# Routing each batch row to its experts inside the attention segment before the expert stage, with pages that run on across batch rows, and bias sums behind or in the tile loop

## The chip, the cores and the metric

One core of one Trainium2 chip runs the whole program in one launch. The metric is the device time of one execution in microseconds (us), less is better. The engines are TensorE (PE in the rows, its weight loads PEld), VectorE (DVE), ScalarE (ACT), GpSimd (POOL) and SyncE (SP); ACT, POOL and SP also issue DMAs ("ACTq" and the like are their queues).

## The reference, cut to what matters

The input is x of 4 batch rows × 512 tokens × 128 features. Twelve sublayers follow each other, each as `x = layernorm(x + sublayer(x))`: attention over the tokens, attention over a context of 77 tokens and a feed-forward part, four times. The feed-forward parts of layers 1, 2 and 3 are mixtures of experts, and the change is about these:

```python
# layer 1: 8 experts with 512 hidden units, the best one is taken
probs = softmax(x @ Wr + br); gate = max(probs); idx = argmax(probs)
y = gate * (relu(x @ W1[idx] + b1[idx]) @ W2[idx] + b2[idx])
# layer 2: 16 experts with 512 hidden units, the best 2, relu
# layer 3: 31 experts with 128 hidden units, the best 3, gelu, plus a shared expert and x:
y = shared(x) + sum_over_the_3_best(gate_e * expert_e(x)) + x
```

## The kernel before

A token's row is 128 floats, so a tile of 128 tokens × 128 features fills the 128 partitions; a batch row is 4 such tiles (QT = 4), all tokens are G = 16. The state `xt` stays on the chip. The program is a row of stages with a barrier of all engines between them (L105–115).

**Attention segments.** `segment(Plan(...))` runs several sublayers for the four batch rows interleaved. There are three: the first ends ahead of the experts of layer 1 (L2524), the second ahead of those of layer 2 (L2537), the third holds one attention over the context ahead of those of layer 3 (L2549). The class `Plan` writes the order of each engine's work by hand-made costs: `light` and `attend` put a task of a job (`q_split`, `post_a`, `back`, `root` ...) at a planned time, `needs` names what must stand ahead of it, `length` its assumed duration, and `count` draws up one list for each engine. At the end of a sublayer of batch row u, DVE takes bn_stats and bn_aggr (L1475), POOL computes the inverse root of the variance by six small operations (task `root`, L1698–1708), DVE scales the row into `xt`, PE transposes it (L957) and ACT copies the result into `xT[:, u]` (L1461). That copy is a row's last work in a segment.

**Expert stages.** `routed_experts` (L1774–2256) is a stage of its own after each segment, for 8, 16 and 31 experts with top 1, 2 and 3. All of it begins behind the barrier.

1. Routing, for all 16 token tiles at once: PE computes the logits (L1902, L1905); DVE subtracts the maximum, ACT takes the exponential, DVE normalises and picks the top experts (L2054–2108); PE counts with matmuls how many earlier tokens chose the same expert (L1917–1925); DVE turns this into a slot of a DRAM array `sorted` (L2110–2142), in which each expert's tokens stand together in tiles of 128. ACT has copied `xt` into rows of 130 floats (L2004): 128 features, the gate, and the number of the token.
2. POOL sends the rows off by indirect DMAs of 128 rows (L2249), 16 × top of them: 16, 32 and 48.
3. Meanwhile DVE works out which expert owns each tile and which lanes of it are valid (`keep_i`, `dump_i`, L2144–2178), PE transposes the gates and multiplies them by the experts' second biases (L1928–1950), and DVE adds this to the residual (L2182).
4. The tile loop, over NT = 16 × top + experts − 1 tiles, 23, 47 and 78 of them (half-empty ones included). SP loads the weights of tile i into one of 5 places (L1882). ACT, in iteration i, issues the load of tile i + 5 into one of 7 places `x_in` (`rows_in`, L2018–2021), copies the transposed tile i + 1 (L2026) and applies the activation to its half of the hidden units of tile i (L2040). PE, in iteration i, transposes tile i + 2 (L1955), does the first matmul of tile i + 1 (`up`, L1965) and the second of tile i (`down_proj`, L1980). DVE applies the other half of the activation (L2205, layers 1 and 2 only), then in `finished(i)` computes the destination of each row from `x_in`, `keep_i` and `dump_i` into `y_slot` (L2191, L2196) and scales the result by the gate (L2193). POOL sends the tile's 128 rows to `by_token` in DRAM by an indirect DMA (L2254). `y_out` and `y_slot` have 5 places, so `finished(i)` waits until the DMA of tile i − 5 has landed.
5. SP loads `by_token` back, DVE adds and normalises (L2215–2240), PE and ACT transpose for the next stage.

`rows_in(n)` overwrites the place of tile n − 7. It waits until PE has transposed that tile and DVE has finished with it:

```python
since(act, t_full, n - X_SLOTS + 1)
since(act, y_ready, n - X_SLOTS + 1)
```

## Time and profile before

| | |
|---|---|
| device time, median of 3 runs | 2512.96 us (2501.08 to 2529.7) |
| the profiled execution's own time | 2522.71 us, span 2520.9 us |
| mean granted clock of TensorE | 0.870 |
| PE busy | 2059.6 us, 82% of the span |
| DVE busy | 1479.7 us, 59% |
| ACT busy | 1162.7 us, 46% |
| POOL busy | 590.5 us, 23% |
| chain that ended last: largest line | POOL `sorted` L2249, 2% of the span |

The busy shares are means over attention segments, in which PE is nearly always busy, and expert stages, in which it is idle for long parts. The program's line numbers (L...) are those of the kernel before.

### The profile page before, as it was taken

How to read it: one execution, taken by the hardware profiler on the slowest of the kernel's cores; microseconds unless marked ns; L12 is line 12 of the kernel's file. 1: busy time of each engine (PE TensorE's matmuls, PEld its weight loads, DVE VectorE, ACT ScalarE, POOL GpSimd, SP SyncE). 2: the span in 40 equal slices, each digit the busy share in tenths (PEclk: the TensorE clock that was granted, in tenths of full speed). 3: DMA queues.
4: the chain of work that ended last, by engine and by line, in shares of the span. 5: the costliest groups of instructions: out<-in, count | busy, mean ns of one | idle time of the engine just before them, and what ended most of it. 6: DMA issues, size and time to landing. Idle time of an engine off the chain costs nothing. (4 is left out here: it accounts for less than half of the span.)

```text
span 2520.9 us, 44062 instructions
## 1 busy us (share of the span) xinstructions
PE 2059.6 (82%) x15299; PEld 1045.7 (41%) x15318; DVE 1479.7 (59%) x3239; ACT 1162.7 (46%) x2245; POOL 590.5 (23%) x879
## 2 busy tenths in 40 slices
PE   4799999997799999577999999886495997895372
PEld 1233355543333334373554444443492344333252
DVE  5778766657887854256665646444256766437134
ACT  1477766562177765131565566742142442252041
POOL 4111112113411101233021111111540000202673
PEclk8799999999899999686998989887697999896586
DMA  4400011010101100161010100101591000100275
GB/s 146 188 27 27 27 40 38 22 29 1 51 27 32 28 15 16 48 228 51 27 39 22 28 21 11 37 16 50 171 339 38 1 1 1 45 17 17 66 215 150
DMA packets 135672, 148.30 MB, mean 59 GB/s; under 512 B 30033, under 2 KB 120593, under 8 KB 134174
## 3 DMA queue, kind: packets, MB, share of 16 engines
q1 hardware_dynamic: 97374, 100.77, 13.5%
q10 hardware_dynamic: 30272, 28.61, 3.5%
q0 software_dynamic: 7808, 16.10, 1.8%
q8 instruction: 125, 2.05, 0.3%
q14 instruction: 93, 0.76, 0.1%
HBM read 72.43 MB, written 26.99 MB: 39 GB/s over the span
## 5 line engine op out<-in xcount | busy, mean ns | idle before, releaser
L1413 ACT ACTIVATE probs<-psE 128x512 f32<-128x512 f32 (+2 forms) x1248 | 699.6, 584 | 410.6 <-PE psE L1150 189.5
L1550 DVE TENSOR_REDUCE maxima<-psM 128x2 f32<-128x1024 f32 (+4 forms) x640 | 677.7, 1081 | 350.7 <-PE psM L1220 137.6
L1243 PE MATMUL psE<-q_stack,k_stack 53*128 53x512 bf16 (+3 forms) x1152 | 372.8, 361 | 46.1 <-ACT probs L1413 35.5
L1220 PE MATMUL psM<-k_stack,q_stack 51*128 51x512 bf16 (+3 forms) x1280 | 351.6, 350 | 10.1 <-DVE maxima L1550 7.5
L1243 PEld LDWEIGHTS psE<-q_stack,k_stack 53*128 53x128 bf16 x1152 | 98.2, 94 | 244.4 <-ACT probs L1413 156.0
L1698 POOL TENSOR_SCALAR pool_t<-mean_var 128x4 f32<-128x4 f32 x60 | 15.0, 251 | 670.2 <-DVE mean_var L1475 666.5
L1220 PEld LDWEIGHTS psM<-k_stack,q_stack 51*128 51x128 bf16 x1280 | 102.6, 98 | 165.2 <-issue 89.7
L2254 POOL DMA_INDIRECT by_token<-probs,y_slot x148 | 141.8, 958 | 118.2 <-DVEq L2198 99.3
L2026 ACT COPY probs<-psE 128x128 f32<-128x128 f32 x148 | 39.4, 266 | 267.3 <-PE psE L1955 173.5
L1150 PE MATMUL psM<-masks_bf,ident_bf 64*128 64x128 bf16 (+2 forms) x832 | 156.4, 271 | 5.1 <-DMA k_stack<-k_parts 4.9
L1150 PE MATMUL psE<-masks_bf,ident_bf 64*128 64x128 bf16 (+2 forms) x960 | 156.9, 249 | 0.0
L1263 PE MATMUL psB<-probs,values 128*32 128x256 f32 (+3 forms) x1728 | 155.2, 431 | 1.4 <-ACT probs L1413 0.9
L1263 PE MATMUL psA<-probs,values 128*32 128x256 f32 (+3 forms) x1600 | 150.0, 447 | 2.8 <-ACT probs L1413 1.7
L995 POOL CAST k_parts<-work 128x512 bf16<-128x512 f32 (+2 forms) x29 | 12.6, 434 | 404.3 <-issue 237.3
L1150 PEld LDWEIGHTS psE<-masks_bf,ident_bf 64*128 64x128 bf16 x960 | 94.3, 98 | 28.7 <-issue 4.1
L1243 PE MATMUL psE<-q_stack,kc_stack 53*77 53x512 bf16 x256 | 96.8, 434 | 10.4 <-ACT probs L1413 9.3
L995 POOL CAST q_parts<-work 128x512 bf16<-128x512 f32 x36 | 22.1, 614 | 348.1 <-DVE work L1504 208.4
L1965 PE MATMUL psM<-probs,values 128*128 128x128 f32 x476 | 83.6, 300 | 24.6 <-issue 17.6
L1150 PEld LDWEIGHTS psM<-masks_bf,ident_bf 64*128 64x128 bf16 x832 | 81.1, 101 | 29.0 <-issue 15.6
L1965 PEld LDWEIGHTS psM<-probs,values 128*128 128x128 f32 x476 | 66.8, 202 | 39.5 <-issue 22.0
L2249 POOL DMA_INDIRECT sorted<-probs,slot_i x48 | 55.2, 1150 | 99.6 <-DVEq L2142 85.9
L1273 PE MATMUL psB<-masks_bf,ident_bf 128*128 128x512 bf16 x245 | 66.6, 428 | 12.6 <-DVE ot L1583 8.6
(477 smaller groups left out, 3610.0 us busy)
## 6 DMA issues: line engine op xcount, KB each, us to landing
q_stack<-q_parts SPq DMA_DIRECT2D x432, 64.0 KB
values<-experts_dram SPq DMA_DIRECT2D x40, 514.0 KB, 4.8
values<-experts_dram SPq DMA_DIRECT2D x79, 128.5 KB, 2.0
k_stack<-k_parts SPq DMA_DIRECT2D x156, 64.0 KB
hid<-experts_dram SPq DMA_DIRECT2D x15, 514.0 KB, 4.8
work<-experts_dram SPq DMA_DIRECT2D x15, 514.0 KB, 4.9
sorted<-hid ACTq DMA_DIRECT2D x7, 1024.0 KB, 10.7
c_values<-sorted ACTq DMA_DIRECT2D x78, 65.0 KB
```

Of the source, the lines that this page charges most:

```text
L995: me.mark(engine.tensor_copy(out[:, 0, 0:n], src[:, 0:n]))
L1150: last = nc.tensor.matmul(view, ident_bf[lo:lo + 64, side, 0:view.shape[0]], both[lo:lo + 64, side, at:at + wide].unsqueeze(1) .to_broadca ...
L1220: out, len(heads), keys, lo, max_mask(c, t), lambda i, to, start, stop: nc.tensor.matmul(to, q_stack[lo:lo + R_MAX, job.a % Q_SLOTS, pair_ ...
L1243: lambda h, to, start, stop: nc.tensor.matmul(to, ks[lo:lo + R_END, pairs[h], k * P:k * P + c.kn], q_stack[lo:lo + R_END, job.a % Q_SLOTS, ...
L1263: last = nc.tensor.matmul(x_bank[b][32 * j:32 * j + 32, q0:q1], vs[:, k, 2 * pair + hb, :], probs[:, (e.key0 + k) % 2, j, q0:q1], start=k ...
L1273: nc.tensor.matmul(x_bank[b][:, :], ident_bf[:, 0, :], masks_bf[:, 0, 0:S], start=True, stop=True)
L1413: nc.scalar.activation(probs[0:c.kn, m % 2, heads[0]:heads[-1] + 1, q0:S], psE[0:c.kn, n % 2, 0:len(heads) * (S - q0)].rearrange("p (h q) ...
L1550: nc.vector.tensor_reduce(top, psM[:, at:at + len(banks), 0:per * keys].rearrange("p b (h k) -> p b h k", h=per), AX_X, ALU.max, negate=Tr ...
L1965: last = nc.tensor.matmul(psM[:, 2 * (i % 2) + f // 2, f % 2 * P:(f % 2 + 1) * P], w[:, f * P:(f + 1) * P], x_turned[:, i % 2], start=True ...
L2026: nc.scalar.copy(x_turned[:, i % 2], psE[:, i % 2, 0:P]).then_inc(t_taken, 1)
L2249: nc.gpsimd.indirect_dma_start(sorted_x, bass.IndirectOffsetOnAxis(ap=slot_i[:, j, g:g + 1], axis=0), rows_of[j][:, g, :], None).then_inc( ...
L2254: nc.gpsimd.indirect_dma_start(by_token, bass.IndirectOffsetOnAxis(ap=y_slot[:, i % Y_SLOTS, :], axis=0), y_out[:, i % Y_SLOTS], None).the ...
```

## The change

**Routing.** The routing of step 1 moves out of the expert stage. A class `Routing` holds it; a job `route` at the end of each batch row's chain in a segment's plan puts the tasks `stage` (POOL copies the row's tokens into rows of 130), `logits` (PE), `pick_a` (DVE: maximum and subtraction), `soft` (ACT: exponential), `pick_b` (DVE: picks), `ranks` (PE: counts), `slots` (DVE: slots, the table of page owners, the gates) and `scatter` (POOL). An expert's tokens go into pages of 128; a page that one batch row leaves open is continued by the next. The `scatter` tasks of batch rows 0 to 2 are in the segment. Those of row 3 (4 × top) are POOL's first work in the expert stage; ACT waits there for all scatters. The number of tiles is as before.

**Staging.** The staged rows of a batch row stand in `rows_at`. With top 1 and 3 there are two places, with top 2 one. `slot_free` lets `stage` (POOL) and `pick` (DVE) wait until all scatters of the rows before have landed, where the place is used again.

**Tile loop.** `keep_i`, `dump_i` and `y_slot` are gone: unused lanes of a page hold numbers of spill rows, written ahead into `sorted` in DRAM by three ACT DMAs of single elements in the first segment (2944, 6016 and 9984 elements). POOL's indirect DMA of tile i reads the row numbers from column 129 of `x_in` itself. So `rows_in(n)` waits until the DMA of tile n − 7 has landed.

**Bias sums.** The transposes of the gates, the bias matmuls and the sum move behind the tile loop for layers 1 and 2. For layer 3 they are in it, for batch row u at tiles 4 + 8u (transposes), one later (shared expert), three later (bias matmuls) and four later (sum). SP loads the shared expert's weights after the fifth tile's. The gates' transposes use one bank.

**Order of rows.** The last four turns of the second segment are 0, 1, 2, 3 and were 1, 0, 2, 3.

```diff
+    def route(self, job):
+        t = self.ready[job.u]
...
+        for j in range(self.top):
+            self.put(t - 1.0 + j, "stage", job, j)
+        self.put(t, "logits", job)
+        self.put(t + 1.5, "pick_a", job)
+        self.put(t + 2.3, "soft", job)
+        self.put(t + 2.8, "pick_b", job)
+        self.put(t + 6.0, "ranks", job)
+        self.put(t + 7.0, "slots", job)
+        if len(self.routes) < B:
+            for i in range(self.top * QT):
+                self.put(t + 12.0 + 1.1 * i, "scatter", job, i)
...
+            def slot_free(self, eng, u):
+
+                if u >= len(self.rows_at):
+                    eng.wait_ge(self.placed, 16 * QT * self.top * u)
+
+            def scatter(self, u, i):
+
+                j, t = divmod(i, QT)
+                nc.gpsimd.indirect_dma_start(
+                    sorted_rows[self.li - 1],
+                    bass.IndirectOffsetOnAxis(ap=slot_i[:, j, u * QT + t:u * QT + t + 1], axis=0),
+                    self.row_tile(u, j)[:, t, :], None).then_inc(self.placed, 16)
...
                     def rows_in(n):
-                        since(act, t_full, n - X_SLOTS + 1)
-                        since(act, y_ready, n - X_SLOTS + 1)
+                        if n >= X_SLOTS:
+                            wait_loaded(act, y_sent, n - X_SLOTS)
                         act.dma_start(x_in[:, n % X_SLOTS], sorted_x[n * P:(n + 1) * P, :])\
                             .then_inc(x_loaded[n % X_SLOTS], 16)
...
-                        x_row = x_in[:, i % X_SLOTS]
-                        to = y_slot[:, i % Y_SLOTS, :]
-                        me.mark(nc.vector.tensor_tensor(to, x_row.bitcast(I32)[:, D + 1:D + 2], keep_i[:, i:i + 1],
-                                                        ALU.bitwise_and))
-                        nc.vector.tensor_scalar(y_out[:, i % Y_SLOTS], (psA, psB)[i % 2][:, 0:D], x_row[:, D:D + 1],
-                                                None, ALU.mult)
-                        me.wait()
-                        me.mark(nc.vector.tensor_tensor(to, to, dump_i[:, i:i + 1], ALU.bitwise_or))
-                        me.wait()
-                        dve.sem_inc(y_ready, 1)
+                        nc.vector.tensor_scalar(y_out[:, i % Y_SLOTS], (psA, psB)[i % 2][:, 0:D],
+                                                x_in[:, i % X_SLOTS, D:D + 1], None, ALU.mult).then_inc(y_ready, 1)
...
-                    for j in range(top):
-                        pool.wait_ge(placeable, j + 1)
-                        for g in range(G):
-                            nc.gpsimd.indirect_dma_start(
-                                sorted_x, bass.IndirectOffsetOnAxis(ap=slot_i[:, j, g:g + 1], axis=0),
-                                rows_of[j][:, g, :], None).then_inc(placed, 16)
+                    for i in range(QT * top):
+                        routing.scatter(B - 1, i)
                     for i in range(NT):
                         pool.wait_ge(y_ready, i + 1)
                         nc.gpsimd.indirect_dma_start(
-                            by_token, bass.IndirectOffsetOnAxis(ap=y_slot[:, i % Y_SLOTS, :], axis=0),
+                            by_token, bass.IndirectOffsetOnAxis(ap=x_in[:, i % X_SLOTS, D + 1:D + 2].bitcast(I32), axis=0),
                             y_out[:, i % Y_SLOTS], None).then_inc(y_sent[i % Y_SLOTS], 16)
```

The change moves instructions, and two places matter. The first is ACT in the tile loop of layer 1's experts, from the iteration that loads tile 6 (names: `work` is where `x_in` stands, `psE` holds the transposed tile, `probs` the copy and the hidden units; in brackets the semaphores waited for). The kernel before:

```order
L2020 DMA work<-sorted 128x130
L2026 COPY probs<-psE 128x128 [waits uv_full,t_full]
L2040 ACTIVATE probs<-psM,work 128x128 [waits ua_full]
L2040 ACTIVATE probs<-psM,work 128x128
L2020 DMA work<-sorted 128x130 [waits y_ready,t_full]
L2026 COPY probs<-psE 128x128 [waits uv_full,t_full]
L2040 ACTIVATE probs<-psM,values 128x128 [waits down,ua_full]
```

The same place now (L2315 is the load of a tile, L2321 the copy, L2339 the activation):

```order
L2315 DMA work<-sorted 128x130
L2321 COPY probs<-psE 128x128 [waits uv_full,t_full]
L2339 ACTIVATE probs<-psM,work 128x128 [waits ua_full]
L2339 ACTIVATE probs<-psM,work 128x128
L2315 DMA work<-sorted 128x130 [waits y_sent0_1]
L2321 COPY probs<-psE 128x128 [waits uv_full,t_full]
L2339 ACTIVATE probs<-psM,values 128x128 [waits down,ua_full]
```

The order is the same; the load of tile 7 and of each later one now waits for a semaphore of a DMA (`y_sent`), where it waited for DVE and PE.

The second place is POOL at the end of the second segment, from the last `q_split` (the four operations on `q_parts`) on. The kernel before, where L1698 begins a `root` of six operations:

```order
L995 CAST q_parts<-work 128x512 [waits q_split,q_moved1_1,k_split,q_moved1_0,x_free1]
L997 TENSOR_TENSOR work<-work,q_parts 128x512 [waits own_pool]
L999 CAST q_parts<-work 128x512 [waits own_pool]
L1001 TENSOR_TENSOR q_parts<-work,q_parts 128x512 [waits own_pool]
L1698 TENSOR_SCALAR pool_t<-mean_var 128x4 [waits root_done,own_pool,stats_done]
L1700 TENSOR_TENSOR roots<-pool_t,half 128x4 [waits own_pool]
```

And now, where L1126 is a scatter, L2035 the copy of a batch row's tokens and L2051 the first row of a `root`:

```order
L1126 DMA sorted<-staged,slot_i 6016x130 [waits own_pool,route_placed,cleared]
L1126 DMA sorted<-staged,slot_i 6016x130
L1060 CAST q_parts<-work 128x512 [waits q_split,q_moved1_1,k_split,q_moved1_0,x_free0]
L1062 TENSOR_TENSOR work<-work,q_parts 128x512 [waits own_pool]
L1064 CAST q_parts<-work 128x512 [waits own_pool]
L1066 TENSOR_TENSOR q_parts<-work,q_parts 128x512 [waits own_pool]
L1126 DMA sorted<-staged,slot_i 6016x130 x6
L2035 COPY staged<-xt 128x4x128 [waits placed_2,turn_ready]
L2035 COPY staged<-xt 128x4x128 [waits turn_ready]
L1126 DMA sorted<-staged,slot_i 6016x130 [waits own_pool,route_placed,cleared]
L1126 DMA sorted<-staged,slot_i 6016x130 x7
L2051 TENSOR_SCALAR pool_t<-mean_var 128x4 [waits root_done,own_pool,stats_done]
```

The roots of batch rows 2 and 3 followed each other directly; each now stands behind the eight scatters of a row ahead of it, and the copies wait for landings (`placed_2`). DVE has such a wait too: `pick` of rows 1 to 3 begins with it.

## Rows read from the trace of the kernel before

**Rows 1.** Windows: us, PE, PEld, DVE, ACT, POOL busy (count), PEclk, DMA share, GB/s
```profile
1810.00:1890.00 80.00, 79.65 (x712) 79.17 (x711) 45.63 (x208) 33.76 (x126) 40.26 (x42) 1.00 1.00 341
2239.00:2278.00 39.00, 36.15 (x209) 16.18 (x210) 14.11 (x57) 22.43 (x43) 6.20 (x18) 1.00 0.00 1
2390.00:2420.00 30.00, 22.01 (x125) 16.74 (x124) 12.17 (x76) 13.45 (x50) 22.51 (x24) 0.90 0.76 210
2450.00:2488.00 38.00, 24.89 (x135) 19.81 (x133) 14.04 (x86) 14.70 (x53) 28.86 (x31) 0.83 0.64 178
```

**Rows 2.** Timeline: start us, us, engine, line; each segment's last copy, first tile's transpose
```profile
1031.16 0.59 ACT L1461 COPY xT<-psB 128x512 f32<-128x512 f32 x1 [9.90 <-PE psB L957]
...
1071.06 0.45 PE L1955 MATMUL psE<-pack,work 128*128 128x128 f32 x1 [15.13 <-DMA work<-sorted]
...
1732.34 0.59 ACT L1461 COPY xT<-psB 128x512 f32<-128x512 f32 x1 [11.48 <-PE psB L957]
...
1801.43 0.45 PE L1955 MATMUL psE<-pack,work 128*128 128x128 f32 x1 [30.98 <-DMA work<-sorted]
...
2278.29 0.59 ACT L1461 COPY xT<-psB 128x512 f32<-128x512 f32 x1 [8.69 <-PE psB L957]
...
2386.34 0.44 PE L1955 MATMUL psE<-pack,c_values 128*128 128x128 f32 x1 [35.61 <-DMA c_values<-sorted]
```

**Rows 3.** Timeline: layer 1's last scatter, then the first tile's load
```profile
1066.91 0.95 POOL L2249 DMA_INDIRECT sorted<-probs,slot_i  x1 [0.30 <-issue]
...
1069.23 0.32 ACTq L2020 DMA_DIRECT2D work<-sorted  x1
```

**Rows 4.** Timeline: DVE operations of the routing, and a scatter beside a long one
```profile
1752.04 0.18 DVE L2114 TENSOR_SCALAR hres<-hres 128x16 f32<-128x16 f32 x1
1752.25 0.17 DVE L2116 TENSOR_SCALAR hres<-hres 128x16 f32<-128x16 f32 x1
...
1754.60 0.42 DVE L2136 TENSOR_TENSOR probs<-o_raw,probs 128x256 f32<-128x256 f32 x1
...
2317.03 2.68 DVE L2145 TENSOR_TENSOR q_stack<-q_stack,pack 128x2418 f32<-128x2418 f32 x1
2317.11 3.43 POOL L2249 DMA_INDIRECT sorted<-probs,slot_i  x1 [0.30 <-issue]
```

**Rows 5.** Timeline: batch row 0's last copy in the second segment, and in the third
```profile
1676.28 0.59 ACT L1461 COPY xT<-psB 128x512 f32<-128x512 f32 x1
...
2239.07 0.58 ACT L1461 COPY xT<-psB 128x512 f32<-128x512 f32 x1
```

**Rows 6.** Timeline: one iteration in layer 1's tile loop
```profile
1108.08 0.33 ACTq L2020 DMA_DIRECT2D work<-sorted  x1
...
1108.51 0.27 ACT L2026 COPY probs<-psE 128x128 f32<-128x128 f32 x1 [1.10 <-PE psM L1965]
...
1110.15 1.06 PE L1980 MATMUL psB<-values,probs 128*128 128x128 f32 x8
...
1112.06 0.96 POOL L2254 DMA_INDIRECT by_token<-probs,y_slot  x1 [0.94 <-DVEq L2198]
```

**Rows 7.** Line L2254: landings in layer 1's loop, layer 2's, and who waited in layer 3's
```profile
DMA to landing us min/median/max: 2.2/4.7/5.5
DMA to landing us min/median/max: 2.5/4.6/5.8
  DVE y_slot L2191: 20.5, 25
```

**Rows 8.** Timeline: one iteration in layer 3's loop, then one landing waited for
```profile
2393.89 0.33 ACTq L2020 DMA_DIRECT2D c_values<-sorted  x1
...
2395.51 0.35 DVE L2193 TENSOR_SCALAR probs<-psB,c_values 128x128 f32<-128x128 f32 x1
...
2408.17 0.96 POOL L2254 DMA_INDIRECT by_token<-probs,y_slot  x1 [0.30 <-issue]
...
2411.56 0.16 DVE L2191 TENSOR_TENSOR y_slot<-c_values,q_stack 128x1 int32<-128x1 int32 x1 [0.66 <-DMA by_token<-probs,y_slot]
```

More of the change, by code:

```diff
@@ L143, in __init__ @@
         self.exp_time = 2.9 if not self.wide else {None: 11.3, "causal": 9.5, "tril2": 8.5}[masks]
-OPENS = ("q", "k", "v", "rq", "rk", "rows", "gather", "turn", "out", "back", "hidden")
+OPENS = ("q", "k", "v", "rq", "rk", "rows", "gather", "turn", "out", "back", "hidden", "logits", "ranks")
 def pair_and_half(c, g, j):
@@ L435, in needs @@
             return [("root", x, 1)]
+        if task in ("logits", "pick_a", "stage"):
+            old = self.routes[:self.routes.index(job)][-1:]
+        if task == "logits":
+            return [("back_evac", before)]
+        if task == "pick_a":
+            return [("logits", x)] + [("slots", j) for j in old]
+        if task == "soft":
+            return [("pick_a", x)]
+        if task == "pick_b":
+            return [("soft", x)]
+        if task == "ranks":
+            return [("pick_b", x)]
+        if task == "slots":
+            return [("ranks", x)]
+        if task == "stage":
+            return [("post_b", before)] + [("scatter", j, self.top * QT - 1) for j in old]
+        if task == "scatter":
+            return [("slots", x), ("stage", x, self.top - 1)]
         if task == "back":
@@ L486, in closes @@
         task, x = item[0:2]
-        closed = {"o_copy": "values", "share": "gather", "mix": "local", "post_a": "out", "gelu": "hidden"}.get(
+        closed = {"o_copy": "values", "share": "gather", "mix": "local", "post_a": "out", "gelu": "hidden",
+                  "pick_a": "logits", "slots": "ranks"}.get(
             task, task[:-5] if task.endswith("_evac") else None)
@@ L1003, in build, with segment @@
         bias_kept = [False] * K_SLOTS
-        def segment(plan, weights, meanwhile=None, rest_needed=False):
+        def segment(plan, weights, routing, meanwhile=None, later=None, rest_needed=False):
             use = plan.use
@@ L1041, in segment @@
             q_roped_no, k_roped_no = numbered("DVE", "rq_evac"), numbered("DVE", "rk_evac")
+            routed_no = {task: numbered(engine, task) for engine, task in (("DVE", "pick_a"), ("ACT", "soft"), ("DVE", "pick_b"),
+                                                                           ("DVE", "slots"))}
+            assert [j.u for j in plan.routes] == list(range(B))
             quant_no, gelu_no = numbered("DVE", "quant_c"), numbered("ACT", "gelu")
@@ L1432, in _ @@
                                 meanwhile()
+                            if later is not None and e.n == 8:
+                                later()
+                        elif task == "soft":
+                            act.wait_ge(route_shifted, routed_no["pick_a"][job])
+                            nc.scalar.activation(routing.lg, routing.lg, ACT.Exp).then_inc(route_exped, 1)
                         elif task == "turn_evac" and job.kind == "quantized":
@@ L1662, in _ @@
                         if task == "q_split":
+                            if later is not None and job.a == 2:
+                                number_spills(pool)
                             if job.att.rope:
```

612 lines of the change are left out of this document (362 added, 250 removed).

## The prediction

> **What bounds the kernel now.** I read the windows view first, because the shares of the whole span mix stages with different limits. In the expert stages of layers 1 and 2 the tile loop is bound by PE and the weights together: PE is busy 79.65 of 80 us with a DMA share of 1.00 [rows 1]; 42 `by_token` DMAs in those 80 us make 1.90 us a tile. In layer 3's loop no engine is full except POOL (28.86 of 38 us in 31 DMAs), and a tile takes 30/24 to 38/31 us, 1.23 to 1.25 [rows 1]. Then the timeline at the stages' starts: from the end of a segment's last copy to the first tile's transpose PE does little but wait, for 1071.06 − 1031.75 = 39.3 us, 1801.43 − 1732.93 = 68.5 and 2386.34 − 2278.87 = 107.5 [rows 2]. That is 215 us of exposed routing, and the change goes after it. Last the lines of the loop, for what hangs between one tile's output and a later tile's load.
>
> **Routing, what it removes.** Behind the last copy only batch row 3 is left. Its path: logits 1.7 us and maximum 0.5; exponential 0.4; picking, 10, 17 and 25 dependent DVE operations; ranks on PE 0.6; slots, 24, 28 and 32 of them, and 5 for the owners; the barrier, 0.8; then 4, 8 and 12 scatters and the way to the first tile. An operation on 16 columns comes every 0.21 us and one on 256 every 0.46 [rows 4]; a batch row's have 32, 64 and 124 columns, so picking is taken at 0.22, 0.255 and 0.30 and the slots at 0.21. A scatter costs 0.95 + 0.30 = 1.26 us of POOL, the last lands 2.3 us after its start [rows 3], and the first tile's load takes 1.8 to the transpose (1071.06 − 1069.23). Sum for layer 1: 1.7 + 0.5 + 0.4 + 2.2 + 0.6 + 6.1 + 0.8 + 3 × 1.26 + 2.3 + 1.8 = 20.2; in the same way 28 and 39 us, and with the gates kept ahead of the barrier 20.7, 30.4 and 40.3. The stages thus lose 18.6, 38.1 and 67.2, together 124 us.
>
> **Routing, what the segments pay.** PE is 93% busy in the third (36.15 of 39 us) while POOL has 6.20 [rows 1], so much is covered, not all.
> - First segment: some 40 small DVE operations a batch row, 9.5 us. Other rows' attention runs beside them and there are two staging places. Nothing to 15 us; I take 8.
> - Second: one staging place. The order shows that the root of batch row 2 stands behind the scatters of row 1 and that of row 3 behind those of row 2, and both `pick` and `stage` wait for landings. So the rows form a chain: 8 × 1.26 + landing 2.3 for the scatters, 17 × 0.255 + 28 × 0.21 = 10.2 for DVE, and 6 for logits, exponential, ranks, root and transposes, 28.7 us a row. Three links from row 0's copy at 1676.3 [rows 5] end at 1762, and row 3's last copy was at 1732.3 [rows 2]: 30 later, and some 7 for the rest of row 3's own tail. I take 37. It could be nothing, if row 0's scatters start early enough, or 45.
> - Third: POOL gets 36 × 1.26 = 45.4 us of scatters and nine copies (no row shows one; of as many columns as ACT's copy of 0.59 [rows 2], taken at 0.6 to 1) beside its 6.2, about 59 in the 39.2 us between the copies of rows 0 and 3 [rows 2, 5]. Part of it falls behind; 14 late, bounds 5 and 20.
>
> So of 124 us some 8 + 37 + 14 = 59 go back and 65 are kept. Bounds: 40, and the full 124 if all of it is hidden.
>
> A scatter that stands beside a DVE operation on 2418 columns took 3.43 us instead of 0.96 [rows 4]. The Trainium skill, "SBUF — State Buffer", section "SBUF: two separate sides", explains this by a port pair that DVE and GpSimd lock against each other, so that descriptors can't be written. This rule speaks against scatters inside a segment, where DVE is never long at rest. By that row 24 to 72 scatters would cost up to 2.5 us more each; but segments have no operation so long, and my sum takes no such surcharge.
>
> **Tile loop, what it adds.** This is the part that decides. ACT's order is the same as before, but the load of tile i + 5 in iteration i now waits for the landing of `by_token` of tile i − 2, where it waited for DVE's end of it. Behind that waiting load in ACT's queue stand the copy of the transposed tile i + 1 and the activation of tile i. So there is a ring over two tiles: landing of i − 2, load issued, copy, `up` of i + 1, `down_proj` of i, scaling by DVE, `by_token` of i issued, landing. In layer 1 this took 1112.06 − 1108.08 = 3.98 us from load to POOL, of which I take off 0.6 for the copy's wait for PE and the operations on `y_slot` that go: 3.4 [rows 6]. The landing is between 2.2 and 5.5 us, median 4.7 and 4.6 in the loops of layers 1 and 2, where DMA was full [rows 7]. A slower loop loads the DMA less (1.90 / 3.4 is 56%), so I take 3.5. One tile is half the ring: (3.4 + 3.5)/2 = 3.45, against 1.90. The wait exists for tiles 7 to NT − 1, 16 and 40 of them: 56 × 1.55 = 87 us. With an unloaded landing (2.3) it is 56 × 0.95 = 53, with 4.7 it is 56 × 2.15 = 120.
>
> In layer 3 the chain from load to DVE is 2395.86 − 2393.89 = 1.97 us at the higher level of PE's clock, 0.3 less the `y_slot` operations, plus 0.4 to POOL: 2.1; at the lower level (the window's clock is 0.76 to 0.90) up to 2.6 [rows 1, 8]. DVE waited 25 times for `by_token` even at distance 5 [rows 7]; one of these landed 3.39 us after POOL's start [rows 8]. With 2.3 + 2.7: (2.3 + 2.7)/2 = 2.5 against 1.25 for 71 tiles: 89 us. Bounds: (2.1 + 2.3)/2 gives 67, (2.6 + 3.4)/2 gives 124.
>
> Together +176, bounds +120 and +244.
>
> The Trainium skill, "DMA: Bandwidth & Descriptors", section "Latency and other measured facts", says that the roughly 2 us fixed cost of a DMA is mostly the receipt's way to the memory and grows with load. The trace agrees: 2.3 us unloaded [rows 3], 4.7 loaded [rows 7]. By the unloaded figure alone the loops would cost 120 us, by the loaded one about 240.
>
> **The rest.** Bias sums of layers 1 and 2 ahead of the loop were beside the scatters; behind it they are partly beside the return of `by_token`: 1.5 each, 3. In layer 3 four copies and four gelus join ACT's ring: 4 (0 to 5). The three DMAs of single elements are issued by ACT amid attention: 2 (0 to 11). Two DVE operations and the table of pages go: in the sums above. Together 9.
>
> **Sum.** −65 + 176 + 9 = +120 on the profiled execution's 2522.7, which gives 2643. That execution stands 9.7 above the median of the three runs, 2512.96; against the median I expect 2633.
>
> **The rivals.**
> - *The landing stays hidden, the kernel is faster.* The ring decides only when chain + landing exceed two tiles: 3.8 us in layers 1 and 2, 2.5 in layer 3. With a chain of 3.4 the landing would have to be 0.4 us and no row shows one under 2.2 [rows 7]; but if ACT in truth runs a tile or two ahead of what I read, it holds. Then the time is 2513 − 65 + 9 = 2457, or 2398 with all of the 124. Chance 0.08.
> - *Unloaded landings, and segments that swallow the routing.* −124 + 120 + 9 = +5 at the extreme, −90 + 130 + 9 = +49 halfway: 2518 to 2562. For it speaks that attention leaves POOL nearly empty; against it the chain in the second segment. Chance 0.20.
> - *PE's clock falls in the loops.* Now 1.00 in layers 1 and 2, where PE is never idle, and 0.76 to 0.90 in layer 3 [rows 1]. If the loops of layers 1 and 2 are granted the lower of its two levels, that lengthens `up` and `down_proj` from 1.06 each to 2.1: the ring grows by 2.1, a tile by 1.05, over 56 tiles 59 us more: 2692. Against it speaks layer 3's loop, at 0.90 with PE busy for 22 of 30 us. Chance 0.17.
> - *The change does not hide the routing:* the segments pay all 124, +185 + 59: 2757. Chance 0.03.
> - My forecast, 2575 to 2680: 0.52.
>
> **How the numbers follow.** A measurement of this kernel tells about 1% from no change, 2488 to 2538. Faster comes from the first rival and a tail of the second: 0.10. Same: the lower half of the second and luck in the first, 0.12. Slower: the rest, 0.78. The range runs from 2535, which leaves out the first rival and the floor of the second, to 2705, which takes in the fallen clock and leaves out the sum of all upper bounds. The likeliest case's own range is 2575 to 2680.
>
> **What would show it.** Right: in the loops of layers 1 and 2 a `by_token` about every 3.4 us and PE busy near 60%, with ACT's loads waiting for the DMA `by_token`; in layer 3 one every 2.5 us; from the last copy to the first transpose 21, 30 and 40 us; the second segment's last batch row late, with DVE waiting for `sorted` in `pick`. Wrong: a tile still at 1.9 and 1.25 us, which would make the kernel faster; a ring of over 8 us, by landings or a clock at 0.5; or a second segment as long as before.

## The result, and the profile after

The changed kernel takes 2766.15 us (median of 4 runs, 2746.39 to 2770.89), the kernel before 2518.7 us over the runs made beside it. The ratio is 1.0975, 95% interval 1.0888 to 1.1062: it is slower by some 245 us (247 between the two medians). The profiled execution took 2763.59 us with a span of 2761.8; its mean clock is 0.847.

The loops first, in the windows view of the changed kernel (columns as in [rows 1]). The first row is layer 2's loop, the second layer 3's.

```profile
1880.00:1980.00 100.00, 61.34 (x480) 55.59 (x480) 27.09 (x86) 22.27 (x84) 27.07 (x29) 0.98 0.61 190
2600.00:2660.00 60.00, 34.20 (x132) 27.28 (x132) 8.40 (x23) 13.71 (x46) 20.10 (x21) 0.53 0.35 92
```

Against [rows 1], PE fell from 79.65 of 80 us to 61.34 of 100 in layer 2's loop, and POOL starts 29 `by_token` DMAs in 100 us where it started 42 in 80. Layer 3's loop is near the lower of PE's two clock levels (0.53 in this window, 0.56 over the whole loop), where the clock was 0.83 to 0.90. (The prediction says 0.76 to 0.90; 0.76 is the DMA share that stands beside the clock in [rows 1].) Over the loops of layers 1 and 2 the clock is 0.91 and 0.96, and was 1.00. The line of the `by_token` DMA (L2429 now) in layer 2's stage says who waits, and how long a landing takes:

```profile
who waited for it (us, times):
  ACT probs L2321: 114.4, 39
...
DMA to landing us min/median/max: 2.2/3.3/3.8
```

L2321 is ACT's copy of the transposed tile, the instruction behind the waiting load. Before, nobody waited for this DMA in layers 1 and 2.

The ring itself, in the timeline of layer 2's loop:

```profile
1935.30 0.33 ACTq L2315 DMA_DIRECT2D work<-sorted  x1
...
1936.47 0.96 POOL L2429 DMA_INDIRECT by_token<-probs,work  x1 [3.46 <-DVE probs L2373]
...
1938.78 0.96 POOL L2429 DMA_INDIRECT by_token<-probs,work  x1 [1.35 <-DVE probs L2373]
...
1939.84 0.33 ACTq L2315 DMA_DIRECT2D work<-sorted  x1
...
1940.26 0.27 ACT L2321 COPY probs<-psE 128x128 f32<-128x128 f32 x1 [3.74 <-DMA by_token<-probs,work]
...
1943.31 0.96 POOL L2429 DMA_INDIRECT by_token<-probs,work  x1 [3.58 <-DVE probs L2373]
...
1946.49 0.33 ACTq L2315 DMA_DIRECT2D work<-sorted  x1
```

A load issued at 1935.30 leads to POOL's DMA at 1938.78: a chain of 3.48 us. The DMA started at 1936.47 releases the load at 1939.84, 3.37 later, and the one at 1943.31 releases that at 1946.49, 3.18 later. From 1939.84 to 1946.49, 6.65 us, pass two tiles.

The starts of the expert stages, the last copy of each segment and the first transposes (compare [rows 2]):

```profile
1069.77 0.58 ACT L1775 COPY xT<-psA 128x512 f32<-128x512 f32 x1 [8.69 <-PE psA L1022]
...
1094.98 0.83 PE L2254 MATMUL psE<-pack,work 128*128 128x128 f32 x2 [19.74 <-DMA work<-sorted]
...
1830.80 0.58 ACT L1775 COPY xT<-psA 128x512 f32<-128x512 f32 x1 [8.10 <-PE psA L1022]
...
1863.65 1.02 PE L2254 MATMUL psE<-pack,work 128*128 128x128 f32 x2 [25.60 <-DMA work<-sorted]
...
2456.62 0.58 ACT L1775 COPY xT<-psB 128x512 f32<-128x512 f32 x1 [22.06 <-PE psB L1022]
...
2518.66 0.94 PE L2254 MATMUL psE<-pack,c_values 128*128 128x128 f32 x2 [30.46 <-DMA c_values<-sorted]
```

From such rows the span can be cut into phases: to the last copy of a segment (from the `by_token` before it), from there to the first transpose, and from there to the last `by_token` DMA. The last of these start at 1121.5, 1895.7 and 2487.8 us before, and at 1174.6, 2027.6 and 2728.5 after.

| phase | before | after | more | forecast |
|---|---|---|---|---|
| segment 1 | 1031.2 | 1069.8 | +38.6 | +10 |
| segment 2 | 610.8 | 656.2 | +45.4 | +40 |
| segment 3 with group attention | 382.6 | 429.0 | +46.4 | +14 |
| exposed routing 1, 2, 3 | 39.3, 68.5, 107.5 | 24.6, 32.3, 61.5 | −96.9 | −124 |
| loops 1, 2, 3 | 50.4, 94.3, 101.5 | 79.6, 163.9, 209.8 | +207.1 | +180 |
| the end | 33.1 | 33.3 | +0.2 | |

(To the forecast's column I have given the 2 us of the element DMAs to segment 1, the 3 of the bias sums to segment 2 and ACT's 4 to the loops.) So the routing in the segments, with the DMAs of single elements, costs 130 us and saves 97. And the loops cost 207. A row of this table for a segment is good to some 10 us: the profiles of `before_wait` and `before_spill`, whose second segment is that of the kernel before, give 610 and 599 us for it, and those of `undo_wait`, `near3` and `uw_parity`, whose first segment is that of the changed kernel, give 1056, 1068 and 1065.

In segment 1 a first part is lost early, between the last copies of two batch rows that follow each other. The kernel before and the changed one:

```profile
176.56 0.59 ACT L1461 COPY xT<-psB 128x512 f32<-128x512 f32 x1 [0.50 <-PE psB L957]
...
231.22 0.59 ACT L1461 COPY xT<-psA 128x512 f32<-128x512 f32 x1 [0.50 <-PE psA L957]
```
```profile
183.93 0.59 ACT L1775 COPY xT<-psB 128x512 f32<-128x512 f32 x1 [0.50 <-PE psB L1022]
...
252.40 0.58 ACT L1775 COPY xT<-psA 128x512 f32<-128x512 f32 x1 [1.40 <-PE psA L1022]
```

The step is 54.7 us before and 68.5 after. The 7 us by which the first copy is late are not of the change: over all profiles of this case this copy stands between 176.3 and 184.6 us, early and late with either routing. Inside the step lie the three DMAs of single elements (timeline, then the table of DMAs with KB and us to landing):

```profile
228.80 2.17 ACTq L897 DMA_DIRECT2D sorted<-logits  x2
231.00 7.06 ACTq L897 DMA_DIRECT2D sorted<-rprobs  x1
```
```profile
sorted<-rprobs ACTq DMA_DIRECT2D x1, 39.0 KB, 28.3
sorted<-logits ACTq DMA_DIRECT2D x1, 23.5 KB, 14.3
```

39 KB take 28.3 us, and ACT is held for 9.2 us by issuing the three. The windows view of the changed kernel for the 28 us behind the first issue, and of the kernel before for the same 28 us:

```profile
229.00:257.00 28.00, 19.33 (x95) 5.11 (x97) 10.47 (x17) 9.87 (x18) 0.00 (x0) 0.57 1.56 5
```
```profile
229.00:257.00 28.00, 26.55 (x227) 8.48 (x226) 22.90 (x27) 21.64 (x40) 3.55 (x4) 1.00 0.01 2
```

The DMA engines are full (a share over 1 counts packets that overlap) and move 5 GB/s; PE does 95 matmuls where it did 227, DVE and ACT half of their work, and the clock has fallen to 0.57. What PE waits for in these 28 us is ACT, once, for as long as ACT's queue is held (timeline); behind that it is busy without a break, at the lower level of its clock (windows view):

```profile
238.82 0.61 PE L1536 MATMUL psE<-q_stack,k_stack 53*128 53x512 bf16 x1 [8.67 <-ACT probs L1722]
```
```profile
239.00:252.00 13.00, 13.00 (x72) 3.26 (x69) 7.41 (x11) 6.34 (x12) 0.00 (x0) 0.50 1.90 3
```

So of the 13.8 us that the step is longer 8.7 are the issuing and the rest goes by at the lower clock; no engine waits for over a microsecond for a transfer there.

In the third segment two waits show, the second line in the open behind the last copy:

```profile
DVE k_stack L1144 <- DMA sorted<-values,slot_i: 12.1, 1, 12.1
```
```profile
2479.96 0.28 DVE L1144 TENSOR_REDUCE k_stack<-k_stack 128x4 f32<-128x124 f32 x1 [13.21 <-DMA sorted<-k_stack,slot_i]
```

L1144 is the first operation of `pick`. It waits for the scatters of the batch row just ahead, though layer 3 has two staging places: `slot_free` waits for 16 × QT × top × u, the scatters of all rows before u.

### The profile page after: what moved, and what is told of

Read it like the earlier page. It is cut to its first block and busy times, and to the rows that moved or that the text cites. A ratio compares the mean times of both kernels' runs of the same rounds, so it can differ in the third digit from the quotient of the medians.

```text
span 2761.8 us, 44710 instructions
## 1 busy us (share of the span) xinstructions
PE 2199.9 (80%) x15597; PEld 1100.7 (40%) x15597; DVE 1515.4 (55%) x3461; ACT 1152.9 (42%) x2246; POOL 597.7 (22%) x906
## 5 line engine op out<-in xcount | busy, mean ns | idle before, releaser
L1536 PE MATMUL psE<-q_stack,k_stack 53*128 53x512 bf16 (+3 forms) x1152 | 380.3, 367 | 51.3 <-ACT probs L1722 41.5
L1513 PE MATMUL psM<-k_stack,q_stack 51*128 51x512 bf16 (+3 forms) x1280 | 357.6, 354 | 11.7 <-DVE maxima L1865 9.1
L2321 ACT COPY probs<-psE 128x128 f32<-128x128 f32 x148 | 39.3, 265 | 426.8 <-DMA by_token<-probs,work 160.3
L2264 PE MATMUL psM<-probs,values 128*128 128x128 f32 x476 | 100.8, 344 | 136.5 <-issue 136.4
L1556 PE MATMUL psB<-probs,values 128*32 128x256 f32 (+3 forms) x1728 | 161.1, 446 | 2.6 <-issue 1.2
L2264 PEld LDWEIGHTS psM<-probs,values 128*128 128x128 f32 x476 | 81.9, 241 | 158.0 <-issue 157.7
L2051 POOL TENSOR_SCALAR pool_t<-mean_var 128x4 f32<-128x4 f32 x60 | 14.9, 248 | 578.5 <-DVE mean_var L1789 574.6
L1566 PE MATMUL psA<-masks_bf,ident_bf 128*128 128x512 bf16 x417 | 106.4, 411 | 10.7 <-DVE yt L1932 4.2
L2429 POOL DMA_INDIRECT by_token<-probs,work x70 | 67.0, 958 | 192.3 <-DVE probs L2373 191.7
L2429 POOL DMA_INDIRECT by_token<-probs,c_values x78 | 74.6, 957 | 139.4 <-DVE probs L2373 129.8
L2373 DVE TENSOR_SCALAR probs<-psA,c_values 128x128 f32<-128x128 f32 x39 | 13.7, 351 | 144.4 <-PE psA L2279 144.4
## 6 DMA issues: line engine op xcount, KB each, us to landing
sorted<-hid ACTq DMA_DIRECT2D x7, 1024.0 KB, 10.7
```

The lines of the kernel that those rows point to most:

```text
L1513: out, len(heads), keys, lo, max_mask(c, t), lambda i, to, start, stop: nc.tensor.matmul(to, q_stack[lo:lo + R_MAX, job.a % Q_SLOTS, pair_ ...
L1536: lambda h, to, start, stop: nc.tensor.matmul(to, ks[lo:lo + R_END, pairs[h], k * P:k * P + c.kn], q_stack[lo:lo + R_END, job.a % Q_SLOTS, ...
L1556: last = nc.tensor.matmul(x_bank[b][32 * j:32 * j + 32, q0:q1], vs[:, k, 2 * pair + hb, :], probs[:, (e.key0 + k) % 2, j, q0:q1], start=k ...
L1566: nc.tensor.matmul(x_bank[b][:, :], ident_bf[:, 0, :], masks_bf[:, 0, 0:S], start=True, stop=True)
L2264: last = nc.tensor.matmul(psM[:, 2 * (i % 2) + f // 2, f % 2 * P:(f % 2 + 1) * P], w[:, f * P:(f + 1) * P], x_turned[:, i % 2], start=True ...
L2321: nc.scalar.copy(x_turned[:, i % 2], psE[:, i % 2, 0:P]).then_inc(t_taken, 1)
```

## The experiments

Times are medians; ratios are to the kernel before, on the same chip.

**The ring, undone and alone.** `undo_wait` gives the landing nothing to wait for: DVE copies the row numbers away.

```diff
-                        if n >= X_SLOTS:
-                            wait_loaded(act, y_sent, n - X_SLOTS)
+                        since(act, t_full, n - X_SLOTS + 1)
+                        since(act, y_ready, n - X_SLOTS + 1)
...
+                        me.mark(nc.vector.tensor_copy(y_slot[:, i % Y_SLOTS, :], x_row.bitcast(I32)[:, D + 1:D + 2]))
```

> The changed kernel, but DVE copies the row numbers into y_slot with five places again and the load of tile n waits as before for PE and DVE, not for the landing of by_token. If the ring through the landing is all that slowed the loops, a tile falls from 3.3 to 1.9 us in layers 1 and 2 and from 2.67 to 1.27 in layer 3, the loops lose 31 + 70 + 108 = 209 us, and the time is about 2766 - 209 = 2557. Rival: the loops are slow for another reason (pages in another order, a lower clock of PE, bias sums inside the loop): the loops keep more than half of it, 2660 or more.

Measured: 2545.86 us, ratio 1.0127 (1.0082 to 1.0171); 220 us of 247 are gone (by the ratios 213 of 245). The loops of layers 1 and 2 are at 1.90 and 1.89 us a tile, that of layer 3 at 1.42 and not at 1.27. The three are 31, 70 and 96 us shorter than in the changed kernel; 13 us more than before stay in layer 3's.

`before_wait` puts the same wait into the kernel before:

```diff
-                        since(act, t_full, n - X_SLOTS + 1)
-                        since(act, y_ready, n - X_SLOTS + 1)
+                        if n >= X_SLOTS:
+                            wait_loaded(act, y_sent, n - X_SLOTS)
```

> The kernel before with that one wait exchanged: the load of tile n waits for the landing of by_token of tile n - 7. Nothing else of the change is in it. Ring theory: the three loops grow by about 209 us as in the changed kernel, a little more since y_slot's two operations are still in the ring (0.2 us in two tiles, 13 us over 127 tiles): 2519 + 209 + 13 = 2741. Rival (the slow loops belong to the rest of the change): under 2620.

Measured: 2735.39 us, ratio 1.0854 (1.0794 to 1.0915), 223 us above the kernel before. The loops are at 3.35, 3.42 and 2.75 us a tile. One exchanged wait makes about nine tenths of the result, in either kernel.

`near3` keeps the wait and loads 3 tiles ahead instead of 5.

```diff
-                        if i + X_SLOTS - 2 < NT:
-                            rows_in(i + X_SLOTS - 2)
+                        if i + 3 < NT:
+                            rows_in(i + 3)
```

> The changed kernel with one number other: tiles are loaded 3 ahead, not 5, with the same 7 places. The wait for the landing stays, but for tile i - 4 at iteration i, so the ring spans 4 tiles: (3.4 + 3.3) / 4 = 1.7 us, under the 1.9 of PE, and in layer 3 (2.7 + 2.6) / 4 = 1.3. Ring theory: the loops are at 1.9 and 1.3 to 1.4 us a tile again and the time is 2560 to 2575. Rival (any wait on a DMA on ACT's queue costs, or three tiles are too near to cover a load): over 2650.

Measured: 2610.39 us, ratio 1.0393 (1.0344 to 1.0442). The ring is long enough now, but a tile takes 2.30, 2.37 and 1.60 us. My expectation overlooked that PE transposes tile i + 2 in iteration i, so a load issued 3 ahead has one iteration to land. The line of the transposes in layer 2's stage shows it:

```profile
its engine sat idle before it (us, times) until:
  DMA work<-sorted: 81.9, 41
```

Seven places have to serve both the lead of the loads and the length of the ring. With the wait on a landing they are too few: leads of 5 and 3 tiles both lose, for either reason. A lead of 4 was not run; by the same sum the ring would be (3.4 + 3.3) / 3 = 2.2 us a tile, still over 1.9 (an estimate).

**The DMAs of single elements.** `before_spill` adds them to the kernel before, `uw_slot` takes them out of `undo_wait`.

```diff
+                            if meanwhile is not None and e.n == 8:
+                                spill_sorted_rows()
```

> The kernel before plus the three DMAs of single elements (18944 elements of 4 bytes) that write numbers into the sorted arrays, issued by ACT at the same place of the first segment; the numbers are not used. In the changed kernel 200 to 260 us show a DMA share of 0.82 and landings of 6, 14 and 28 us, and the first segment is 17 to 25 us late from there on. If these DMAs are the cause, this kernel is 15 to 25 us slower than before, with the step near 230 us. Rival (a lower clock of PE in that stretch by chance, or POOL's work): within 6 us.

Measured: 2534.61 us, ratio 1.0085 (1.0057 to 1.0113), 21 us of 2512.62 (14 to 28). The table of DMAs shows much the same, 27.7 us, for the 39 KB.

```diff
-                    me.mark(nc.vector.tensor_scalar(self.row_tile(u, j).bitcast(I32)[:, :, D + 1], ...
+                    me.mark(nc.vector.tensor_tensor(self.row_tile(u, j).bitcast(I32)[:, :, D + 1], self.total,
+                                                    col("ids", u * QT, (u + 1) * QT), ALU.subtract))
...
+                        me.mark(nc.vector.tensor_tensor(y_slot[:, i % Y_SLOTS, :], slot_no[:, i:i + 1],
+                                                        x_row.bitcast(I32)[:, D + 1:D + 2], ALU.subtract))
```

> undo_wait without the three DMAs of single elements: a row carries the distance of its number from its slot, and DVE adds the slot's number of a tile from a table in the place of the copy, so an unused lane (zero) gives a spill row by itself. From before_spill (21 us): 2546 - 21 = 2525, the first segment 15 to 25 us shorter. Rival (they were hidden in the changed kernel): within 5 us.

Measured: 2539.49 us, ratio 1.0113 (1.0082 to 1.0144), 6 us less than `undo_wait` where 21 were expected. It adds one small DVE operation for each batch row and pick, 24 in all, which by the price found below is some 7 us; with that, and intervals of 10 us on either, the whole time neither confirms nor refutes the 21. The pair `uw_two` and `best1` below differs in the same edit, by 18 us between the medians and 13 by the ratios. The profiles are sharper. The step between the two copies shown above is 67.7 to 68.8 us in all six profiles with the three DMAs (the changed kernel, `undo_wait`, `near3`, `uw_parity`, `uw_two` and `before_spill`) and 54.7 in all eleven without. So the DMAs cost 13 to 14 us there; what the 21 of `before_spill` has beyond that is within its interval.

**The staging.** `uw_parity` gives each place a semaphore of its own, `uw_two` also gives layer 2 a second place.

```diff
-                if u >= len(self.rows_at):
-                    eng.wait_ge(self.placed, 16 * QT * self.top * u)
+                n = len(self.rows_at)
+                if u >= n:
+                    eng.wait_ge(self.placed[u % n], 16 * QT * self.top * (u // n))
```

> undo_wait, and where there are two staging places each has a semaphore of its own: row 2 waits for the scatters of row 0, row 3 for those of row 1 (in the changed kernel each waits for all rows before it, so the second place buys nothing). In layer 3 DVE waited 12.1 us for row 1's scatters ahead of row 2's picks and 13.2 us for row 2's ahead of row 3's, the latter in the open. If those waits are on the path, the third segment and the stretch behind it lose 20 to 25 us: 2546 - 22 = 2524. Rival (POOL's scatters are the bound there, the wait only shows it): the time of undo_wait, within 5 us.

Measured: 2533.12 us, ratio 1.0106 (1.0054 to 1.0157), 13 us less than `undo_wait` between medians that were taken on two chips, 5 by the ratios, with intervals of 11 us on either: the whole time alone does not show the gain. The profile does. In it the third segment from row 0's copy to row 3's shrinks from 87.7 to 74.8 us and the exposed part from 60.7 to 52.0, where these stretches repeat to within 1 us in the other profiles of the same code.

```diff
+                    if top == 2:
+                        self.rows_at.append(col("band", 0, top * QT * RW))
```

> uw_parity, and layer 2 gets a second staging place (in a part of the constants that only the first segment uses). In the changed kernel the second segment is 31 to 45 us longer than before; DVE waited 9.1 us there for landings and PE 9.2 us for DVE's picks. If the single place is the cause, 20 to 30 us go: 2500. Rival (the order: roots behind scatters on POOL, picks amid DVE's attention work, PE waiting in order at `ranks`): under 8 us.

Measured: 2521.72 us, ratio 1.0022 (0.9993 to 1.0052), 21 us less than `uw_parity` by the ratios. The stretch between the same two copies in the second segment goes from 90.6 to 79.6 us; it is 56.1 in the kernel before. So the single place, on which my term of 37 us for that segment rested, explains a third of what that stretch lost.

**All three together**, `best1`: `undo_wait`, `uw_two` and `uw_slot`.

> undo_wait, uw_two and uw_slot together. If the three causes are separate the gains add up: 2546 - 22 - 24 - 21 = 2479, 1.3% under the kernel before. Rival (they hide each other, or the segments' cost is the instruction order itself): 2510 to 2530.

Measured: 2503.77 us, ratio 0.9972 (0.9936 to 1.0008). The causes add up to −42 (−39 by the ratios), not −67; it is level with the kernel before.

**DVE or POOL.** `dve_more` adds 30 dependent operations on four columns to each of the batch rows 0 to 2 of each segment, `pool_more` 10 copies of a batch row on POOL.

```diff
+                for _ in range(0 if last else 30):
+                    me.mark(nc.vector.tensor_scalar(self.total, self.total, 1.0, None, ALU.mult))
+                    me.wait()
```

> best1 with 30 more small dependent operations on DVE (6.3 us) for each of the batch rows 0 to 2 in the segments, 57 us of DVE in all. If DVE's routing is what lengthens the segments, they grow by nearly as much where DVE is on the path: third segment 12 to 19, the others 5 to 15 each, 2504 + 35 = 2539. Rival (POOL's scatters and roots are the path): under 8 us.

```diff
+                            for _ in range(10 if j == 0 and job.u < B - 1 else 0):
+                                me.wait()
+                                me.mark(nc.gpsimd.tensor_copy(routing.row_tile(job.u, j)[:, :, 0:D], xt[:, job.u]))
```

> best1 with 10 more copies of a row on POOL (6.1 to 6.6 us) behind the staging copy of each of the batch rows 0 to 2, 57 us of POOL in all. If DVE is the path, POOL has room: under 8 us. Rival (roots wait behind POOL's routing work, as my prediction had it for the second segment): 2504 + 20 to 40.

Measured: 2591.03 us (ratio 1.031, 1.0232 to 1.0388) and 2523.71 us (1.0051, 1.0016 to 1.0086), against 0.9972 for `best1`. In the profiles the added operations take 6.6 to 7.6 us a row on DVE, some 65 in all and not 57, and 6.7 on POOL, 60 in all. So 65 us more of DVE cost 85 (63 to 107), and 60 of POOL 20. The stretches from row 0's copy to row 3's in the profiles:

| kernel | segment 1 | segment 2 | segment 3 |
|---|---|---|---|
| before | 59.7 | 56.1 | 39.2 |
| the changed kernel | 71.2 | 90.7 | 87.8 |
| best1 | 71.9 | 80.1 | 74.8 |
| dve_more | 104.0 | 104.7 | 92.2 |
| pool_more | 74.8 | 82.7 | 78.8 |

Work added on DVE lengthens the three stretches by 74 us together, work added on POOL by 10: DVE is on the path there and POOL mostly is not. That the routing's own DVE work is what lengthened them from the kernel before to `best1` is argued from this and from the order, and no run shows it directly. In `best1`'s timeline of the third segment one batch row's block of slots and gates stands ahead of the next row's normalisation, on which that row's transposes and its own routing hang:

```profile
2241.16 0.18 DVE L1206 TENSOR_SCALAR k_stack<-k_stack 128x31 f32<-128x31 f32 x1
...
2251.85 0.35 DVE L1802 TENSOR_SCALAR xt<-yt,mean_var,roots 128x128 f32<-128x128 f32 x1
```

10.7 us, and 6.9 of picks just before it (2232.74 to 2239.64).

**The bias sums.** `best2` is `best1` with them ahead of the loop in all layers.

```diff
-            turned_at = {4 + 8 * u: u for u in range(B if shared else 0)}
+            turned_at = {}
...
+                    for u in range(B):
+                        turn_gates(u)
+                    for u in range(B if shared else 0):
+                        shared_up(u)
+                    for u in range(B):
+                        add_bias(u)
+                    pe.wait_ge(b_taken, B)
                     turned(0)
```

> best1 with the gates' transposes, the shared expert and the bias sums ahead of the tile loop in all three layers, while POOL still scatters the last row (PE is idle there for 15 to 30 us). In undo_wait layer 3's loop shows four gaps of 2 to 2.5 us in POOL's steps of 1.26, one for each bias sum in the loop (1.42 against 1.265 us a tile), and the sums behind the loops of layers 1 and 2 are in the open. If these placements cost, the loop of layer 3 loses 10 us and the others 1 to 2 each: 2504 - 12 = 2492. Rival (they then delay the first tile by as much): 2500 to 2508.

Measured: 2504.42 us, ratio 0.9982 (0.9942 to 1.0022). Layer 3's loop is at 1.265 us a tile again, where `best1` has 1.40, and saves 10 us; but the exposed part ahead of it grows from 53.2 to 62.9. The rival was right. How the sums in the loop cost can be read in `undo_wait`, where one stands between two of POOL's DMAs that otherwise come every 1.26 us:

```profile
2406.65 0.96 POOL L2434 DMA_INDIRECT by_token<-probs,y_slot  x1 [0.30 <-issue]
2410.45 0.96 POOL L2434 DMA_INDIRECT by_token<-probs,y_slot  x1 [2.84 <-DVEq L2379]
```

DVE had waited 2.91 us for the bias matmuls there, with the next tiles behind it.

**The order of rows.** `before_turns` is the kernel before with the changed kernel's turns.

```diff
-        ] for u in range(B)], [0, 1, 2, 3, 0, 1, 2, 3, 1, 0, 2, 3]), linear)
+        ] for u in range(B)], [0, 1, 2, 3, 0, 1, 2, 3, 0, 1, 2, 3]), linear)
```

> The kernel before with the last four turns of the second segment 0, 1, 2, 3 instead of 1, 0, 2, 3, nothing else. In the runs so far the second segment is 21 to 45 us longer than before, and two staging places took only 10 of that. If the order of rows is a cause of its own, this kernel is 8 to 15 us slower than before (2524). Rival (the order is free, the routing work costs all of it): within 4 us.

Measured: 2532.72 us, ratio 1.009 (1.0057 to 1.0123), 22 us more. But its profiled execution has no longer phase: the second segment takes 612.3 us against 610.8. That execution can't settle it: it took 2523.16 us, among the fastest of its ten, and the profiled one of the kernel before took 2522.71, among its slowest. Its clock over ten runs is 0.863 to 0.876, that of the kernel before mostly 0.871 to 0.884.

**Moving work off DVE.** `best3` is `best1` but lets POOL compute the gates and the open rows; `best4` also has the old turns, `after_turns` the old turns alone.

```diff
+                                routing.move_open(me)
+                                routing.keep_gates(me, nc.gpsimd, job.u)
+                                me.wait()
+                                pool.sem_inc(route_listed, 1)
                             routing.scatter(job.u, item[2])
```

> best1 with the gates and the row at which a page stays open computed by POOL, ahead of its scatters, for batch rows 0 to 2: 4 to 8 of DVE's some 50 small operations a row, about 1 to 2 us a row. dve_more (57 us of DVE more: 85 us longer) and pool_more (57 us of POOL more: 15 to 20 us longer) price DVE's microsecond in a segment at 1.3 to 1.5 and POOL's at 0.2 to 0.3. By that price best3 gains 1.4 x 13 us - 0.3 x 40 us = 6 to 12: 2495. Rival (the moved operations make DVE wait for POOL ahead of the next picks): no gain or a loss of 5 to 10.

> best3 with the last four turns of the second segment 1, 0, 2, 3 again, the rows routed in that order. before_turns showed 22 us for that order in the kernel before (0.9%), though no phase of its one profile is longer. If the order costs as much here, 2495 - 15 to 22 = 2476. Rival (the routing's own work fills the gaps that the order leaves): within 5 us of best3.

> best1 with the turns 1, 0, 2, 3 alone, POOL's part of best3 not in it. If the order of rows is a cause of its own here too: 2504 - 15 to 22 = 2486, and best3 against best4 shows the same step. Rival: within 5 us of best1.

Measured: 2505.58 us (ratio 0.9966, 0.9938 to 0.9995), 2501.13 (0.9943, 0.9918 to 0.9969) and 2502.6 (0.9962, 0.9928 to 0.9996). Each step is 1 to 6 us, less than was expected and within the intervals of each other. `best3` shortens the third segment's stretch only from 74.8 to 72.0 us, and the second's not at all (80.1 to 82.3); the 6 to 12 us that DVE's price promised did not come. The 22 us of `before_turns` do not come back in these kernels. `best4` is the one version whose interval stays well on the faster side of both kernels: 0.6% under the kernel before, and by the ratios 9.4% under the changed one.

## Why the prediction was wrong

It said slower, 2633 us, with 2705 as the upper end; measured are 2766. The direction and the main mechanism, the ring, were right. Two steps failed: "what the segments pay", above all 14 us for the third segment, and with it the exposed part of layer 3, priced at 40.3 us and measured at 61.5. Between the two profiled executions the measured sum is +241 us where I had +120. Of the 121 us between them 32 are in the third segment, 27 in the exposed parts, 27 in the loops, 29 in the first segment (12 of them the DMAs of single elements, 7 to 11 from steps that vary or lie ahead of the routing) and 5 in the second.

- **"Third: ... 14 late, bounds 5 and 20": wrong in size and in its reason.** Measured +46. I had priced POOL's 59 us of work there. The runs show that added POOL time costs a third of its length and added DVE time 1.3 times its length. `uw_parity` takes 13 us off, the wait for a staging place. What stands in the rest is a block of 17.6 us a row of DVE's picks and slots ahead of the next row's normalisation, for which my sum of the third segment had no term at all; that this block makes the rest is argued, not shown.
- **"The stages lose 18.6, 38.1 and 67.2": measured 14.7, 36.2 and 46.0.** The third is short by 21. I took the two staging places of layer 3 to mean that row 3 waits only for row 1; `slot_free`'s count says all rows before it. That wait of 13.2 us stood in the diff. `uw_parity` took 9 us of it off; the other 12 stay open. (My 39 for this path also adds up wrongly; its own terms give 37.)
- **"The three DMAs of single elements ...: 2 (0 to 11)": wrong.** They cost 13 to 14 us in the first segment, and 21 (14 to 28) in the whole time of `before_spill`. I had taken most of the issuing as hidden "amid attention". ACT's queue is held for 9.2 us, and PE waits 8.7 of them in the open; about 5 more go while PE, busy all the time, works at the lower level of its clock (0.50 over 13 us). That the DMA engines are full for some 28 us holds up no engine in the trace.
- **The tile loop: right, 27 us short, within its bounds.** The ring was as drawn: a chain of 3.48 us where I had 3.4, landings of 3.2 to 3.4 where I had 3.5, 3.43 us a tile in layer 2 where I had 3.45. `undo_wait` and `before_wait` confirm it as a cause at 220 and 223 us. Against `undo_wait` the ring alone is 101 us in layers 1 and 2 where I had 87, and 96 in layer 3 where I had 89. The clock over layer 3's loop is 0.56, by which my upper bound for its chain was the nearer one. The bias sums in layer 3's loop, which I had at 4 (0 to 5), cost 13 there (`undo_wait`) and 10 of them go when they are taken out (`best2`). The rival of a fallen clock had it in the loops of layers 1 and 2, where it stayed at 0.91 and 0.96.
- **The first and second segment.** Without the DMAs and what lies ahead of them the first pays some 14 to 17 us where I had 8, about my upper bound of 15; the second 45 where I had 37 and an upper bound of 45. For the second I had built a chain through one staging place, landings and roots behind scatters; a second staging place gave back 11 of 35 us in that stretch, and added POOL work ahead of the roots costs it 3. So the size is near and the reason holds for a third of it.
- The rival in which the landing is hidden is refuted, as is the one with unloaded landings and free segments. The one to which I gave 0.03, that the segments pay all 124 and nothing is hidden, came true in its routing part: they paid 130 (117 without the DMAs of single elements) and saved 97. Its total, 2757, is near the measured time partly by luck, since its other 59 us stand for a clock at the lower level in loops 1 and 2.
- The surcharge for scatters beside DVE, by the Trainium skill, "SBUF — State Buffer", section "SBUF: two separate sides", was rightly left out: the scatters of the third segment in the changed kernel took 0.95 to 1.11 us each. My account of that section was too wide: it gives the missing descriptors for DVE operations in a two-port mode, and for one with two inputs in SBUF, as the operation on 2418 columns is, the lock against a GpSimd operation that reads SBUF. Which of them made the 3.43 us no run here shows. On the Trainium skill's "DMA: Bandwidth & Descriptors", section "Latency and other measured facts", the trace agrees again: with the DMA share down from 1.00 to 0.61 the median landing went from 4.6 to 3.3 us.

## What stays open

Why the turns 0, 1, 2, 3 cost 22 us in the kernel before, in a lower clock and in no phase of the one profile, and next to nothing in `best1`. What makes up the 12 to 36 us by which the three stretches of `best1` are still longer than before: DVE's picks and slots by argument, but the one run that took 1 to 2 us a row of them off DVE (`best3`) gained nothing clear of noise.

## What to carry to other kernels

Before a wait is moved from "the engine is done with it" to "its DMA has landed", draw the ring: what hangs on the landing, through which queue, and back to the same DMA. Its length divided by the tiles it spans is a floor for the time of a tile, and a copy of one column by an engine that has room may be all it takes to cut it. And work that is cut into four pieces to be hidden keeps its fixed cost per instruction four times; price it on the engine that is in order with the next row, whatever its busy share says.

## What the runs showed of the hardware that I had not expected

- A DMA of 9984 single elements of 4 bytes (39 KB) takes 28 us to land and holds ACT's queue for 7 us, while the DMA engines are full and move 5 GB/s. With two smaller ones it delays the stretch around it by 13 to 14 us, by the held queue and a lower clock of PE behind it, and the whole kernel by 21 (14 to 28).
- Layer 3's loop goes at the pace of POOL's indirect DMAs: in the kernel before 76 of its 77 steps are 1.26 or 1.27 us long, while DVE, PE and ACT have room.
- A DVE microsecond added to the segments cost about 1.3 us of time (85 us for 65), a POOL microsecond about a third (20 for 60).
